# Weight tables loaded earlier, a reordered last attention step, four-block transfers and paced gathers in an attention and fast-feedforward kernel

## The edit

- The SBUF of the two later weight tables now lies over tiles that the first stage is done with early; their loads are issued by SyncE in the last two steps of the first stage, no longer in the second, and their padding comes by DMA instead of GpSimd's memset.
- In the last sequence's step the maxima row is handled first on VectorE, its low part is sent by SyncE's queue, transposed scores alternate between two pairs of banks, TensorE adds the mask and GpSimd's select falls away there; allocation and scatters of the last sequences are put earlier.
- A block's rows lie 48 rows apart in DRAM, so that four blocks are 4 KB in one piece for each partition; loads and stores move four blocks, where they moved two. Three operations per step compute the new positions.
- The gathers of q and k wait for ScalarE's events, three to two pairs.

```diff
+        def by_page(ap):
+            return ap.rearrange("(s g) d -> s g d", g=BLOCKS)
...
             def step(b, n, u):
+                if b == NB - 1:
+                    sp.wait_ge(xn_done, T * NB)
+                    sp.wait_ge(v_ps, NB)
+                    for k in range(PIECES):
+                        load_table(1, k)
+                if b == NB:
+                    sp.wait_ge(st_ps, PAIRS * (NB - 1))
+                    for k in range(PIECES):
+                        load_table(2, k)
+                if b == NB - 1:
+                    sp.wait_ge(ml_sb, b + 1)
+                    sp.wait_ge(st_ps, PAIRS * (b - 1))
+                    sp.dma_start(q4[u][KS + 1:KS + 2, :, :].bitcast(FP), m_lo[:].bitcast(FP)).then_inc(m_row, 16)
...
+            def load_quad(q):
+                ge(sp, xbT_ps, 2 * (q - QB + 1))
+                sp.dma_start(xb[q % QB][:], quad_rows(xs_dram[q // QUADB], q % QUADB)).then_inc(xb_in[q % QB], 16)
+            def store_quad(q):
+                sp.wait_ge(y_sb, 2 * (q + 1))
+                sp.dma_start(quad_rows(ys_dram[q // QUADB], q % QUADB), yb[q % QB][:]).then_inc(y_out[q % QB], 16)
...
-                pe.wait_ge(sel_sb, PAIRS * b + 2 * r + 2)
+                pe.wait_ge(sel_sb if b < NB - 1 else exp_sb, PAIRS * b + 2 * r + 2)
...
+                    if j == 2 and b >= NB:
+                        scatter(b - 4, 2)
+                        for tree in range(TREES if b == NB + 2 else TREES - 1):
+                            scatter(b - 3, tree)
-                    if j >= LAG and has(b, 0):
+                    if j >= LAG and has(b, 0) and b < NB - 1:
                         select(b, j - LAG)
...
+            def paced(tree, t):
+                g = (tree + 1) * PAIRB + 3 + t // 3 * 2
+                if t % 3 == 0:
+                    gp.wait_ge(xbT_sb, min(g + 3, TREES * PAIRB))
+                elif t % 3 == 1:
+                    gp.wait_ge(y_sb, g + 1)
+                else:
+                    gp.wait_ge(h_sb, 2 * min(g + 3, TREES * PAIRB))
...
-                    gp.wait_ge(y_ps, (tree + 1) * PAIRB + t * (PAIRB - 2) // (NB * T))
+                    paced(tree, t)
```

More of the change, by code:

```diff
@@ L50 @@
 RING = 3
-NAL = 22
+NAL = 25
 PIECES = 4
@@ L56 @@
 XB = 8
+QB = XB // 2
 PAIRB = BLOCKS // 2
+QUADB = BLOCKS // 4
 W2, B1 = C * HID, C * HID + D
@@ L84, in build @@
         mask2 = sb("mask2", [P, 2 * P], BF)
+        maskT = sb("maskT", [P, P], BF)
         trib = sb("trib", [P, P], BF)
@@ L112, in at @@
             return sb(name, shape, dt, scope)
-        wq, wk, wv, wo = (at(n, [P, C, D]) for n in ("wq", "wk", "wv", "wo"))
-        ndT = at("ndT", [P, C, TREES * NODES])
-        ndb = at("ndb", [P, T, TREES * NODES])
+        wq, wk = (at(n, [P, C, D]) for n in ("wq", "wk"))
         xt = [at(f"xt{i}", [P, T, D]) for i in range(2)]
         ct = [at(f"ct{i}", [P, C, S]) for i in range(2)]
-        xr = [at(f"xr{i}", [P, T, D]) for i in range(2)]
         xn = [at(f"xn{i}", [P, T, D]) for i in range(2)]
@@ L123, in build @@
                                   for n in ("q_hi", "q_lo", "k_hi", "k_lo"))
-        q4 = [at(f"q4{i}", [KM, NH, S], FR) for i in range(2)]
-        k4 = [at(f"k4{i}", [KM, NH, S], FR) for i in range(2)]
+        q4, k4 = [], []
+        for i in range(2):
+            q4.append(at(f"q4{i}", [KM, NH, S], FR))
+            k4.append(at(f"k4{i}", [KM, NH, S], FR))
+        wv, wo = (at(n, [P, C, D]) for n in ("wv", "wo"))
+        ndT = at("ndT", [P, C, TREES * NODES])
+        ndb = at("ndb", [P, T, TREES * NODES])
+        xr = [at(f"xr{i}", [P, T, D]) for i in range(2)]
         vp = [at(f"vp{i}", [P, T, NH, 32]) for i in range(2)]
@@ L146, in build, with carve @@
         scope.close()
+        tables = sb("tables", [P, 2 * LEAVES * WROW])
+        wl = [wl0[:]] + [tables[:, t * LEAVES * WROW:(t + 1) * LEAVES * WROW].rearrange("p (l n) -> p l n", l=LEAVES)
+                         for t in range(2)]
         wb = [sb(f"wb{i}", [P, 2, WROW]) for i in range(UP)]
-        xb = [sb(f"xb{i}", [P, 2, D]) for i in range(XB)]
+        xb = [sb(f"xb{i}", [P, 4, D]) for i in range(QB)]
         xbT = [sb(f"xbT{i}", [P, C, 2, P]) for i in range(2)]
         hT = [[sb(f"hT{i}_{e}", [P, P]) for e in range(2)] for i in range(2)]
-        yb = [sb(f"yb{i}", [P, 2, D]) for i in range(UP)]
+        yb = [sb(f"yb{i}", [P, 4, D]) for i in range(QB)]
         q_all, k_all = (sb(n, [P, NB, T * D]) for n in ("q_all", "k_all"))
[L153 to L165, removed]
+        carved = [0]
+        def carve(n, *shape):
+            first = carved[0]
+            carved[0] += n
+            assert carved[0] <= 2 * LEAVES * WROW
+            part = tables[:, first:first + n]
+            return part.rearrange("p (t d) -> p t d", t=shape[0]) if shape else part
+        vr = [carve(T * D, T) for _ in range(U)]
+        qT, kT = ([carve(C * S) for _ in range(2)] for _ in "qk")
+        pr = [carve(T * S, T) for _ in range(2)]
+        prT = [carve(T * S, T) for _ in range(2)]
+        m2, mb2, sum2, rsum2 = ([carve(T) for _ in range(2)] for _ in range(4))
+        x1r = [carve(T * D, T) for _ in range(U)]
+        res = [carve(T * D, T) for _ in range(U)]
         consts, weights, vp_ones = sem("consts"), sem("weights"), sem("vp_ones")
@@ L184, in build @@
         passed = sem("passed")
+        maskT_ok = sem("maskT_ok")
         m_row, k_ones = sem("m_row"), sem("k_ones")
@@ L225, in scattered, with st_banks @@
             eng.wait_ge(scat[tree][m % RING], 16 * T * (m // RING + 1))
+        def st_banks(b, p):
+            return S_BANKS if b == NB - 1 and p % 2 == 1 else ST_BANKS
         def has(b, k):
@@ L294, in zero_pages, with load_table @@
                 for tree in range(TREES):
-                    sp.dma_start(xs_dram[tree][zero_from(b) * RUN:zero_from(b + 1) * RUN, :].rearrange("(p r) d -> p r d", p=P),
-                                 zero[:].unsqueeze(1).to_broadcast([P, k, D])).then_inc(done, 16)
+                    sp.dma_start(by_page(xs_dram[tree])[:, zero_from(b):zero_from(b + 1), :],
+                                 zero[:, 0:k * D].rearrange("p (r d) -> p r d", d=D)).then_inc(done, 16)
+            def load_table(t, k):
+                ls = slice(k * LEAVES // PIECES, (k + 1) * LEAVES // PIECES)
+                sp.dma_start(wl[t][:, ls, 0:W2], leafw1[t, :, ls, :]).then_inc(wt_late[t], 16)
+                sp.dma_start(wl[t][0:HID + 1, ls, W2:WROW], leafw2[t, :, ls, :]).then_inc(wt_late[t], 16)
+                sp.dma_start(wl[t][HID + 1:P, ls, W2:WROW],
+                             zero[HID + 1:P, 0:WROW - W2].unsqueeze(1).to_broadcast([P - HID - 1, LEAVES // PIECES, WROW - W2])
+                             ).then_inc(wt_late[t], 16)
             def first_weights(k):
@@ L398, in _ @@
                 scattered(sp, 0, m)
-            for g in range(XB):
-                load_pair(g)
+            for q in range(QB):
+                load_quad(q)
             for tree in range(1, TREES):
@@ L404, in _ @@
             for g in range(TREES * PAIRB):
[L405 to L409, removed]
+                if g % 2 == 1:
+                    store_quad(g // 2)
+                    if g // 2 + QB < TREES * QUADB:
+                        load_quad(g // 2 + QB)
             def rows(ap, b):
@@ L470, in scores_T @@
                         pe.wait_ge(k_ones, b + 1)
-                ge(pe, exp_sb, PAIRS * b + p)
+                if b < NB - 1 or p == 0:
+                    ge(pe, exp_sb, PAIRS * b + p)
+                elif p >= 2:
+                    pe.wait_ge(exp_sb, PAIRS * b + p - 1)
                 for e in range(2):
-                    t, ps, q, k = 2 * p + e, ST_BANKS[:, e, :], q4[u], k4[u]
-                    mm(ps[:, 0:S], k[0:KM, t, 0:P], q[0:KM, t, :], start=True, stop=True)
-                    last = mm(ps[:, S:S + P], k[0:KM, t, P:S], q[0:KM, t, P:S], start=True, stop=True)
+                    t, ps, q, k = 2 * p + e, st_banks(b, p)[:, e, :], q4[u], k4[u]
+                    if b < NB - 1:
+                        mm(ps[:, 0:S], k[0:KM, t, 0:P], q[0:KM, t, :], start=True, stop=True)
+                        last = mm(ps[:, S:S + P], k[0:KM, t, P:S], q[0:KM, t, P:S], start=True, stop=True)
+                    else:
+                        mm(ps[:, 0:S], k[0:KM, t, 0:P], q[0:KM, t, :], start=True, stop=False)
+                        mm(ps[:, S:S + P], k[0:KM, t, P:S], q[0:KM, t, P:S], start=False, stop=False)
+                if b == NB - 1:
+                    pe.wait_ge(maskT_ok, 2)
+                    for e in range(2):
+                        ps = st_banks(b, p)[:, e, :]
+                        mm(ps[:, 0:P], identb[:], maskT[:], start=False, stop=False)
+                        last = mm(ps[:, S:S + P], identb[:], maskT[:], start=False, stop=True)
                 last.then_inc(st_ps, 1)
@@ L503, in rows_of, with rank @@
                 last.then_inc(ndT_ps, 1)
+            def rank(b, u):
```

(95 more changed lines are left out.)

36 lines of the change are left out of this document (15 added, 21 removed).

## The computation

```python
def _L0_xattn_ref(Q, K, V, w_q, w_k, w_v, w_o):   # 16 heads of 16, causal
    ...
    scores = jnp.einsum('bhqd,bhkd->bhqk', q, k) / jnp.sqrt(jnp.float32(D_K))
    scores = jnp.where(causal[None, None], scores, -jnp.inf)
    weights = jax.nn.softmax(scores, axis=-1)
    attn = jnp.einsum('bhqk,bhkd->bhqd', weights, v)
    ...
    return attn @ w_o.T

def _fff(x, node_w, node_b, w1, b1, w2, b2):      # 16 leaves, hidden 64
    cur = jnp.zeros((N,), jnp.int32)
    for _ in range(DEPTH):                        # 4 levels
        score = jnp.einsum('nd,nd->n', xf, node_w[cur]) + node_b[cur]
        cur = 2 * cur + 1 + (score >= 0).astype(jnp.int32)
    leaf = cur - N_NODES
    ...                                           # relu(x @ w1[leaf] + b1[leaf]) @ w2[leaf] + b2[leaf]

x = x + _L0_xattn_ref(_layernorm(x), ctx, ctx, w_q, w_k, w_v, w_o)
h = _layernorm(x)
q, k, v = _fff(h, q's tree), _fff(h, k's tree), _fff(h, v's tree)
x = x + softmax(q @ k.T / 16) @ v                 # within each sequence
```

## Baseline

| | us |
|---|---|
| median of three runs | 720.39 (715.06 to 724.88) |
| the profiled execution's own time | 725.72 |
| its span in the profile | 723.6 |
| TensorE busy | 668.8 (92%) |
| VectorE busy | 435.0 (60%) |
| GpSimd busy | 340.6 (47%) |
| ScalarE busy | 330.4 (46%) |

### Its profile

The page is one execution under the profiler, slowest core; times in us unless marked ns, Lnnn a source line. Parts: engine busy times, 40 slices in busy tenths (PEclk is TensorE's granted clock), DMA queues, the critical chain, the costliest instruction groups (busy, mean ns, idle before and its releaser), DMA issues.

```text
span 723.6 us, 15749 instructions
## 1 busy us (share of the span) xinstructions
PE 668.8 (92%) x5037; PEld 532.0 (74%) x5037; DVE 435.0 (60%) x1311; ACT 330.4 (46%) x625; POOL 340.6 (47%) x544
## 2 busy tenths in 40 slices
PE   7789999999999999999999977549999999989997
PEld 6567878887888788788877855437667777768995
DVE  3454666897888788878876544643333333436664
ACT  2013444444444444444443333028688888843332
POOL 5503333446555655655465265580007737744440
PEclk9759999999999999999998676559999999999999
DMA  6987887789798988978866432359999999966552
GB/s 204 261 242 226 262 249 203 231 262 274 215 266 259 257 236 270 283 216 263 275 211 203 149 120 101 116 189 302 315 314 314 368 311 337 334 190 182 167 160 83
DMA packets 140452, 170.40 MB, mean 235 GB/s; under 512 B 14896, under 2 KB 126048, under 8 KB 140384
## 3 DMA queue, kind: packets, MB, share of 16 engines
q1 hardware_dynamic: 128496, 142.71, 65.1%
q0 software_dynamic: 9216, 25.18, 10.9%
q10 hardware_dynamic: 2672, 1.67, 0.9%
HBM read 89.28 MB, written 79.69 MB: 234 GB/s over the span
## 4 chain that ended last, share of the span: by engine, by line
PE 80%; DMA 8%; SPq 4%; DVE 3%; issue 2%; POOL 1%; ACT 1%; ACTq 0%; DVEq 0%; POOLq 0%
PE banks L719 9%; PE banks L458 8%; PE banks L446 7%; PE banks L490 6%; PE banks L474 5%; PE banks L462 5%; PE banks L710 5%; PE banks L699 4%; PE banks L598 4%; PE banks L764 4%; PE banks L570 4%; PE banks L785 3%; DMA q<-m_lo 3%; PE banks L501 2%; PE banks L475 2%
## 5 line engine op out<-in xcount | busy, mean ns | idle before, releaser
L1337 POOL TENSOR_SCALAR_AFFINE_SELECT pt<-pt 128x256 f32<-128x256 f32 x256 | 99.2, 411 | 192.5 <-ACT pt L816 192.0
L816 ACT ACTIVATE pt<-banks 128x768 f32<-128x768 f32 x128 | 103.7, 810 | 152.2 <-PE banks L475 150.3
L1042 DVE TENSOR_REDUCE mneg<-banks 128x2 f32<-128x512 f32 x240 | 121.9, 548 | 70.6 <-PE banks L462 69.8
L1226 DVE COPY wb<-wl 128x385 f32 x144 | 56.8, 396 | 100.8 <-issue 66.4
L1350 POOL DMA_INDIRECT xs_dram<-xn2s,place x96 | 95.4, 993 | 27.6 <-issue 21.9
L474 PE MATMUL banks<-q,k 66*128 66x256 f32 x256 | 80.1, 364 | 6.5 <-DMA q<-m_lo 4.4
L719 PE MATMUL banks<-wb,hT 128*128 128x256 f32 x288 | 81.2, 405 | 0.0
L458 PE MATMUL banks<-k,q 64*128 64x256 f32 x240 | 75.7, 365 | 5.3 <-DVE mneg L1042 4.0
L458 PEld LDWEIGHTS banks<-k,q 64*128 64x128 f32 x240 | 45.5, 190 | 27.2 <-issue 20.3
L1405 POOL DMA_INDIRECT q_all<-ys_dram,place x32 | 30.5, 953 | 64.7 <-PE banks L719 57.4
L719 PEld LDWEIGHTS banks<-wb,hT 128*128 128x128 f32 x288 | 48.8, 189 | 16.1 <-issue 11.5
(11 more groups left out here) (166 smaller groups left out, 1299.1 us busy)
## 6 DMA issues: line engine op xcount, KB each, us to landing
xb<-xs_dram SPq DMA_DIRECT2D x72, 256.0 KB, 4.9
ys_dram<-yb SPq DMA_DIRECT2D x72, 256.0 KB, 4.5
k<-parts_dram SPq DMA_DIRECT2D x128, 128.0 KB, 3.1
q<-parts_dram SPq DMA_DIRECT2D x128, 128.0 KB, 3.4
xs_dram<-zero SPq DMA_DIRECT2D x45, 256.0 KB, 3.9
parts_dram<-q_hi SPq DMA_DIRECT2D x32, 256.0 KB, 3.3
xs_dram<-zero SPq DMA_DIRECT2D x18, 384.0 KB, 4.9
xt<-x SPq DMA_DIRECT2D x16, 256.0 KB, 5.3
```

The lines of the kernel that those rows point to most:

```text
L816: nc.scalar.activation(pt[:, 2 * p:2 * p + 2, :], ST_BANKS[:, :, 0:S + P], ACT.Exp, scale=SC).then_inc(exp_sb, 1)
L1042: last = nc.vector.tensor_reduce(mneg[1 - u][:, t, 2 * j:2 * j + 2], S_BANKS[:, :, cols], axis=AX.X, op=ALU.max, negate=True)
L1226: nc.vector.tensor_copy(wb[u % UP][:, e, :], wl[tree][:, bass.ds(leaf, 1), :].rearrange("p o n -> p (o n)")).then_inc(w_cp, 1)
L1337: last = pool.affine_select(out=dg, in_=dg, compare_op=ALU.is_ge, fill=0.0, base=0, pattern=[[0, 2], [1, P]], channel_multiplier=-1)
```

## Forecast, written ahead of the run

It took small hand-offs to bound the first stage's last step, TensorE the second stage, and the gathers' arrival the third's start. The sum was 720.4 - 9 - 3 + 2.5, about 711 us, range 701 to 721.

## Timing with the edit

The kernel now needs 0.96% more time.

The changed kernel takes 729.1 us (median of 20 runs, 721.9 to 737.26) against 724.65 us for the kernel before (20 runs, 715.06 to 731.94). The ratio is 1.0096 with a 95% interval from 1.0059 to 1.0134: slower by about 1%.

What follows compares the result with a forecast made beforehand.

Steps and rivals of the forecast that it cites:

- The end of the first stage: Last step of the first stage: weighing begins 6 to 8 us earlier, shorter scatter queue gives 1 to 2, together about 9.
- The late gathers: Between second and third stage: last gather of k waits for pair 72's eviction; issue and landing add about 2.5 us.
- the way to slower: First stage's last step: low maxima row follows 3.1 MB of table in SyncE's queue, some 10 us; about 722 us.
- The second stage: Second stage, bound by TensorE at 2.08 us a pair: larger transfers and early tables give back about 3 us, no more.
- VectorE's extra operations: VectorE's added operations lie beside a TensorE that is busy and cost next to nothing.

## Afterwards

### Why the prediction was wrong

The forecast was 711 us, a gain of 9.5 us, and the kernel became slower by about 1% (729.1 against 724.65 us; the profiled spans are 7.2 us apart). The main cause is the new rule for the gathers: the last gather of k now waits for the eviction of the last pair, where it waited for the matmuls of the pair three before it. That put 10.1 us on the path between the second and the third stage. With the old rule put back and all else of the change kept, the kernel took 717.91 us, and the 10.1 us between the last pairs and the third stage's second transposes were gone; with the new rule alone added to the kernel before, that kernel took 736.06 us, and its span rose by 10.0 us.

The forecast summed three terms, and two of them failed. The end of the first stage was missed by 9.9 us and the gathers by 7.7; if either had come as forecast, the kernel would not have become slower (a sum of -2.6 or -0.5 us instead of +7.2). About 4 us more of the distance to 711 are its starting point, 720.4, the median of three runs, where that of 20 runs is 724.65.

**The late gathers: forecast +2.5 us, measured +10.2 us (+7.64 of waiting and +2.57 of clock).** The forecast let the last gather of k wait for the last pair's eviction and put its issue and landing, 2.5 us, on the path. The wait was right: that eviction ended at 635.38 us and the gather came behind it. What followed was priced at a quarter.

- *An ordinary landing is longer.* With nothing large beside it the gather took 3.03 us to land, and on the page of the kernel before the median of its gathers of v was 3.6 us.
- *GpSimd's own chain: 1.4 us.* Four gathers went out behind one another at 1.25 us from 633.08 on, so that the last was issued at 636.82 and not at 635.38. The rate that the rules ask for is not what changed: the old one spread 32 gathers over 22 pairs, 1.43 us each at 2.08 us for a pair, and three to two pairs are 1.39 us each. But the new rule holds each gather until three to four pairs later. Both streams began at nearly the same time (593.59 and 593.93 us), in the change when the stores of the tree before had landed. The old rule asked for no more than pair 48 then, which was evicted from 589.35 us on, so the gathers could catch up at their own 1.25 us and took 39.8 us from the first to the last; under the new rule they waited for ScalarE nearly each time and took 42.9. The pairs, meanwhile, ended 3.0 us earlier. So the last gather, issued 2.33 us ahead of the last pairs' matmuls before, came 4.11 us behind their start.
- *What it met: 3.1 us.* The first four loads of the residual, 1 MB, are issued when the last pair is evicted (from 635.77 us on). The gather took 6.11 us to land among them and 3.03 us when they were held back. The Trainium skill, "DMA: Bandwidth & Descriptors", section "Queues, rings and completion order", says that each DMA engine takes turns between the queues that have work for it; the two landing times agree with that.
- *The clock: 2.6 us.* In the change TensorE's granted clock was 1.00 from 520 to 630 us. Then it was idle for 8.31 us, and the granted clock was 0.64 from 643 to 652 us, a mean over its levels of 1.2 and 2.4 GHz; eight matmuls of the scores took 3.69 us instead of 1.97, and 2.57 us were lost before it was back at 1.00 (652 to 661 us). Where the idle time was 0.68 us, in the kernel before and with the old rule put back, the clock stayed at 1.00. The Trainium skill, "TensorE: Matmul & The Clock Gate", Part 1, says that the throttled clock is the default and that activity releases it; the trace agrees.

**The end of the first stage: forecast -9 us, measured +0.85 us.** The forecast took the gain from the reordered step as if SyncE's queue were free, and named the queue only as the way to slower. In the change SyncE issued twelve transfers of table 1 from 410.6 to 424.0 us, and the low maxima row behind them; VectorE had it at 419.2, but it landed at 432.4 instead of 425.4. The reordering itself worked: from the last scores, which wait for that row, to the first load of blocks it took 45.45 us instead of 52.79. The row's 7.0 us took this back, and the first load, now of four blocks, took 1.4 us longer (4.13 instead of 2.74).

Another twelve transfers of table 2 stood ahead of the zeroing transfers that the scatters wait for (4.07 us in the change). So moving the row alone did not help: with the row put back on ScalarE's queue the kernel took 728.96 us, as slow as the change, and with the old rule for the gathers put back too, GpSimd waited 10.51 us for a zeroing transfer instead. With the old rule for the gathers and the tables loaded in the second stage, as before the change, the second stage began at 467.28 us, where it was 481.18 with the old rule alone and 481.11 in the kernel before. So a gain of the forecast's size is there for the reordered end without the tables; a part of these 14 us, 3.3 us of them ahead of the row, goes with a higher clock in that execution, and the exact size stays open. It doesn't come free: the second stage then took 22.6 us longer (169.38 against 146.81), and that kernel took 732.71 us.

**The second stage: forecast -3 us and no more, measured -3.85 us.** This step was right in its mechanism. TensorE bounds the stage at 2.08 us for a pair, and the change can take out only what the stage was longer than that. The sum came out a little low because it gave the last pair a full 2.08 us, while the last two pairs stand in one row of 2.05 us. The easier DMA (from 520 to 580 us its share fell to 0.86 from 1.02, at 300 instead of 330 GB/s) gives nothing beyond it.

The terms add up: 0.85 - 3.85 + 7.64 + 2.57 = 7.2 us, the difference of the two spans (730.8 and 723.6). That VectorE's extra operations would cost next to nothing agrees with the steps ahead of the last one: the same group of TensorE's matmuls began at 407.00 us in the change and at 406.91 before. What they cost in the last step was not separated.

What stays open: how much of the 10 us would come back if the new rule named pairs three or four earlier, and whether the row on ScalarE's queue is worth anything at all. Its medians (728.96 against 729.1, and 719.2 against 717.91 with the old rule for the gathers) show nothing beyond the scatter of single runs, which reached from 721.9 to 737.26 us for the change itself.

### What to carry to other kernels

Before pacing a background stream, look up which event its last item waits for, and compare that with the moment at which the next stage needs it. Here the old and the new rule asked for nearly the same rate, but the new one held each gather three to four pairs longer, and a stream that needs 40 us for its 32 items could no longer catch up. When a late item holds up the next stage, add to its issue the queue of its own engine, what it collides with at that moment, and the first microseconds of TensorE at the lower clock. Transfers that are loaded early are free only if nothing short and urgent stands behind them in the same queue.

### What the runs showed of the hardware

- Issuing is no constant cost: while the change loaded table 1, SyncE's issue of the same kind of piece (line 325, 261 KB) took 0.48 us at 411.01 and 2.33 us at 420.37, nine transfers later. The low maxima transfer of 16 KB then took 8.32 us to land, and 6.67 us on ScalarE's queue, so that the other queue spared it little while the tables were moving; it took 4.82 us in the kernel before.
- An idle time of 8.31 us, of 7.95 and of 5.14 us each brought TensorE's clock down (the first scores took 3.69, 3.60 and 3.49 us); one of 0.68 us did not (1.97 us).
- A gather of 128 rows of 1 KB took 6.11, 6.01 and 5.75 us to land beside 1 MB of loads that SyncE issued at the same time, in three kernels, and 3.03 us where these loads were held back.
